# Graph attention on edges sorted by node: segmented maximum scans over tiles of 128, bf16 lookups, projection between the turns of the sort

**Profile.** The page is one execution under the profiler, slowest core; times in us unless marked ns, Lnnn a source line. Parts: engine busy times, 40 slices in busy tenths (PEclk is TensorE's granted clock), DMA queues, the critical chain, the costliest instruction groups (busy, mean ns, idle before and its releaser), DMA issues.

```text
span 5813.5 us, 110387 instructions
## 1 busy us (share of the span) xinstructions
PE 4455.3 (77%) x22407; PEld 3117.1 (54%) x22652; DVE 3763.0 (65%) x10105; ACT 2975.5 (51%) x11152; POOL 2717.6 (47%) x2859
## 2 busy tenths in 40 slices
PE   1221577999999999999999999999938009999910
PEld 1111244666666666666666666666628009999910
DVE  8688647777777777777777777777773312333333
ACT  1410225666666676667666676666622015555510
POOL 0000005666666666666666666666640660000067
PEclk9555787888888888888888888888865559999955
DMA  8000112332333333333333332337660222222245
GB/s 286 0 0 0 50 54 70 79 80 79 82 80 80 80 80 81 80 81 81 79 79 80 80 81 80 80 79 79 79 162 7 83 98 69 70 70 70 70 128 148
DMA packets 333322, 464.81 MB, mean 80 GB/s; under 512 B 123130, under 2 KB 255734, under 8 KB 333030
## 3 DMA queue, kind: packets, MB, share of 16 engines
q0 software_dynamic: 112512, 317.20, 23.2%
q1 hardware_dynamic: 206662, 133.88, 7.6%
q10 hardware_dynamic: 14112, 13.35, 0.7%
HBM read 357.25 MB, written 106.96 MB: 80 GB/s over the span
## 4 chain that ended last, share of the span: by engine, by line
PE 53%; POOL 16%; issue 13%; DVE 11%; ACT 3%; DMA 2%; ACTq 1%; POOLq 0%; DVEq 0%; SPq 0%
PE sums_ps L724 13%; POOL big L529 10%; PE zps L712 7%; PE zps L713 7%; PE zps L803 6%; PE sums_ps L822 6%; PE sums_ps L699 4%; PE tps L681 3%; DVE big L1116 3%; DVE big L1117 3%; POOL ring L604 3%; PE pps L688 2%; POOL routed_x L584 2%; POOL ring L539 2%; ACT big L846 1%
## 5 line engine op out<-in xcount | busy, mean ns | idle before, releaser
L529 POOL DMA_INDIRECT big<-hrows,big x1952 | 1962.5, 1005 | 1931.4 <-DMA hrows<-ring 873.5
L920 ACT ACTIVATE ring<-big,ring 128x64 f32<-128x64 f32 x5856 | 1442.6, 332 | 0.1
L724 PE MATMUL sums_ps<-ring 128*128 128x260 f32 x3904 | 1178.8, 452 | 1.6 <-DVE acc L1326 0.9
L1285 DVE TENSOR_REDUCE ring<-zps 128x2 f32<-128x1024 f32 x976 | 1147.3, 1217 | 43.9 <-issue 38.1
L724 PEld LDWEIGHTS sums_ps<-ring 128*128 128x128 f32 x3904 | 838.4, 227 | 220.0 <-issue 51.5
L712 PE MATMUL zps<-ring,head_sel 12*128 12x512 bf16 x1952 | 755.2, 387 | 64.7 <-issue 62.5
L713 PE MATMUL zps<-ring,big_ident 128*128 128x512 bf16 x1708 | 709.7, 416 | 0.0
L604 POOL DMA_INDIRECT ring<-routed_y,ring x196 | 193.6, 988 | 831.2 <-ACT ring L965 771.8
L910 ACT ACTIVATE ring<-tps 128x512 bf16<-128x512 f32 x488 | 291.3, 597 | 500.7 <-PE tps L681 500.7
L1326 DVE SCALAR_TENSOR_TENSOR acc<-acc,ring,sums_ps 128x65 f32 x1952 | 542.7, 278 | 5.5 <-PE sums_ps L724 4.8
L1274 DVE TENSOR_TENSOR ring<-iota_free,big 128x512 f32<-128x512 f32 x488 | 347.4, 712 | 281.1 <-PE sums_ps L724 274.1
(11 more groups left out here) (206 smaller groups left out, 5482.3 us busy)
## 6 DMA issues: line engine op xcount, KB each, us to landing
big<-hrows,big POOLq DMA_INDIRECT x1952
routed_x<-zero_row SPq DMA_DIRECT2D x1, 25984.0 KB, 79.3
ring<-routed_x SPq DMA_DIRECT2D x203, 128.0 KB, 2.0
routed_y<-ring SPq DMA_DIRECT2D x203, 128.0 KB, 1.7
hrows<-ring ACTq DMA_DIRECT2D x98, 133.0 KB, 1.9
out_dram<-ring SPq DMA_DIRECT2D x97, 128.0 KB, 1.7
ring<-in_x_dram SPq DMA_DIRECT2D x13, 896.0 KB, 5.1
big<-in_L_ffn_W_dram SPq DMA_DIRECT2D x2, 4096.0 KB, 23.4
```

The costliest lines, as they stand in the source:

```text
L529: nc.gpsimd.indirect_dma_start(rows[r][:, t * ROW:(t + 1) * ROW], None, hrows, bass.IndirectOffsetOnAxis(recs[r][:, 2 * t + 1:2 * t + 2], ...
L724: mm = nc.tensor.matmul(sums_ps[r2 % 2][:, 0:SUMS], onehot[r2][:, t * P:(t + 1) * P], msg[r2 % 2][:, t * SUMS:(t + 1) * SUMS], start=(t == ...
L920: ins = nc.scalar.activation(msg[r1 % 2][:, a:a + FEAT], rows[r1][:, t * ROW + h * FEAT:t * ROW + (h + 1) * FEAT], ACT.Copy, scale=msg[r1 ...
L1285: v.tensor_reduce(gmax[:, 2 * half:2 * half + 2], zps[:, half * 1024:(half + 1) * 1024].rearrange("p (h e) -> p h e", h=2), AX.X, ALU.max) ...
```

**Timings so far.**

| what | value |
|---|---|
| median of 3 runs | 5815.4 us (5808.73 to 5817.33) |
| the profiled execution's own time, and its span | 5815.35 us, 5813.5 us |
| busy share of the span | PE 77%, VectorE 65%, ScalarE 51%, GpSimd 47% |
| chain that ended last | PE 53%, POOL 16%, issue 13%, DVE 11% |
| gather L529 | 1952 of them, 1962.5 us busy, 1005 ns each |
| message L920 (128x64, ScalarE) | 5856, 1442.6 us busy, 332 ns each |
| sum L724 (128x260 f32, PE) | 3904 passes for 1952 sums, 1178.8 us busy |
| transpose L681 (128x128 f32, PE) | 1952, 398.9 us busy, 343 ns each |
| maxima L1285 (128x1024, VectorE) | 976, 1147.3 us busy, 1217 ns each |
| one-hot L1274 (128x512, VectorE) | 488, 347.4 us busy, 712 ns each |

**Computes.**

```python
# N=12500 nodes, D=256, E=200000 edges, 4 heads of 64; `src` names the node that collects
def gnn(x, edge, W, a_l, a_r):
    h = (x @ W).reshape(N, H, F)
    h_l = (a_l * h).sum(-1); h_r = (a_r * h).sum(-1)
    row, col = edge[0], edge[1]                       # src, dst
    e = leaky_relu(h_l[row] + h_r[col], 0.2)
    m = segment_max(e, row, num_segments=N)
    ex = exp(e - m[row])
    denom = segment_sum(ex, row, N)[row]
    msg = (ex / maximum(denom, 1e-16))[:, :, None] * h[col]
    return segment_sum(msg, row, N).reshape(N, H * F)

x = x + gnn(layernorm(x), stack([src, dst]), W, a_l, a_r)
x = x + ffn(layernorm(x))      # 8 experts, top 2, gelu, 256 -> 512 -> 256
return x
```

**Modification.** The sort covers 1664 columns, 13 blocks of 128 with no power of two. A bucket is padded to a multiple of 128 only, and the edge stage takes 208 batches of eight tiles. Each tile looks up the scores of its nodes by a one-hot matrix in bf16, from three bf16 pieces, at a bucket number loaded into a register on TensorE. The scores are transposed to 4 lanes x 1024 edges, and two segmented maximum scans on VectorE, one forward and one backward, give every edge the maximum of its segment inside the batch; only the sum that crosses a batch's start is faded. VectorE adds each tile's sums to its bucket, whose number it loads into a register. All messages are made on ScalarE. Segment borders and lanes are written to DRAM after the sort and read back as rows. Normalization and projection of x are spread over the runs of the sort, on TensorE and ScalarE; GpSimd clears the accumulator.

```diff
-GT = 4
-NG = (E + NT * (GE - 1)) // GE
-VB = 16
+VB = 13
+BT = 8
+NB = COLS // BT
+BE = BT * P
...
+def layer_steps():
+    left, out = NT + 2, []
+    for n in range(RUNS.count):
+        fit = (RUNS.steps[n] * 2.0 - 4.0) / 1.9
+        take = max(0, min(left, int(fit)))
...
 # sync: after the sort, through DRAM
+            sp.dma_start(lane_row.rearrange(by_row, v=VB, h=P), lane_bf.rearrange("p (v u) -> p v u", v=VB)).then_inc(s_lrow, 16)
+            sp.dma_start(seg_row[:, 1:COLS * P + 1].rearrange(by_row, v=VB, h=P), ...
+                sp.dma_start(into[:, 0:width], seg_row[0:1, k:k + COLS * P].rearrange("o (p c) -> (o p) c", p=SROWS)).then_inc(s_segin, 16)
+                sp.dma_start(batch_rows[:, j, 0:BE + 1], seg_now[:, j * BE:(j + 1) * BE + 1]).then_inc(s_batch, 16)
 # tensor
             for n in range(RUNS.count):
+                for t in LAYER[n]:
+                    layer_step(t)
...
+            def look_up(q, r):
...
+                for t in range(BT):
+                    b = pe.value_load(bucket_of[0:1, bass.ds(g * BT + t, 1)], min_val=0, max_val=NT - 1)
+                    mm = nc.tensor.matmul(look_ps[:, t * LP:(t + 1) * LP], spread[r1 % 2][:, t * P:(t + 1) * P],
+                                          pieces[:, bass.ds(b * LP, LP)], start=True, stop=True)
+                mm.then_inc(s_look, 1)
...
             def tick(q, r):
+                turn_e(q, r)
+                add_up(q, r, (0, 1))
+                look_up(q, r)
+                add_up(q, r, (2, 3, 4))
+                turn_max(q, r)
+                add_up(q, r, (5, 6, 7))
+                keep(q, r)
 # scalar
+                nc.scalar.activation(m[:, :, FEAT], e_arg[r % 2], ACT.Exp).then_inc(s_ex, 1)
+                nc.scalar.activation(fade_x[r % 2], fade[r % 2], ACT.Exp).then_inc(s_fadex, 1)
+                for t in range(BT):
+                    for h in range(HEADS):
+                        a = t * SUMS + h * HF1
+                        ins = nc.scalar.activation(msg[r % 2][:, a:a + FEAT], rows[r][...], ACT.Copy, scale=...)
+                    ins.then_inc(s_msg, 1)
+                    if t == 0:
+                        act.wait_ge(s_fadex, g + 1)
+                        nc.scalar.activation(fade_d[r % 2], ident[0:HEADS, 0:HEADS], ACT.Copy, scale=fade_x[r % 2]).then_inc(s_faded, 1)
 # vector
+            def maxima(q, r):
...
+                v.tensor_tensor_scan(high[s], segs[s][:, 0:BE], sums2[0:HEADS, :], high[1 - s][:, BE - 1:BE], ALU.add, ALU.max).then_inc(s_high, 1)
+                dve.wait_ge(s_high, g + 2)
...
+                v.tensor_tensor_scan(seg_max[:, ::-1], segs[s][:, BE:0:-1], high[s][:, ::-1], -BIG, ALU.add, ALU.max).then_inc(s_smax, 1)
...
+            def add(q, r, tiles):
...
+                for t in tiles:
+                    n = g * BT + t
+                    b = bucket(n)
+                    dve.wait_ge(s_sum, n + 1)
+                    a = acc[:, bass.ds(b * SUMS, SUMS)]
+                    v.tensor_tensor(a, a, zb[t % 4][:, 0:SUMS], ALU.add).then_inc(s_add, 1)
...
+            def fade_sums(q, r):
...
+                v.tensor_tensor(a, a, keep_ps.unsqueeze(2).to_broadcast([P, HEADS, HF1]), ALU.mult).then_inc(s_kept, 1)
             def tick(q, r):
+                scores(q, r)
+                spread_lanes(q, r)
+                one_hot(q, r)
+                add(q, r, (0, 1, 2))
+                maxima(q, r)
+                add(q, r, (3, 4, 5))
+                arguments(q, r)
+                add(q, r, (6, 7))
+                fade_sums(q, r)
```

More of the change, by code:

```diff
@@ L81, in turned, with upward, groups @@
         return n % 2 == 1
+    def upward(self, level, block):
+        if level >= TOP - 14 or block & 1:
+            return True
+        return self.upward(level + 1, block >> 1) if (block + 1) << level >= VB else False
     def sign(self, k, v, h):
-        if k == TOP:
-            return 1
-        return 1 if ((v * P + h) >> (k - 7)) & 1 else -1
+        if k >= 14:
+            return 1 if self.upward(k - 14, v >> (k - 14)) else -1
+        return 1 if (h >> (k - 7)) & 1 else -1
     def flips(self, n, half):
         k = self.phase(n)
-        cols = range(half * HALF, (half + 1) * HALF)
-        turn = [k <= TOP and self.sign(k - 1, c // P, c % P) != self.sign(k, c // P, c % P) for c in cols]
-        return [self.groups([c - cols[0] for c, t in zip(cols, turn) if t == want]) for want in (True, False)]
+        a, b, _ = HALVES[half]
+        turn = [k <= TOP and self.sign(k - 1, c // P, c % P) != self.sign(k, c // P, c % P) for c in range(a, b)]
+        return [self.groups([c for c, t in enumerate(turn) if t == want], b - a) for want in (True, False)]
     @staticmethod
-    def groups(cols):
+    def groups(cols, width):
         runs = []
@@ L234, in gnn_moe @@
         hst = [ring.carve(ROW) for _ in range(2)]
-        res = [ring.carve(HEADS) for _ in range(2)]
         ring.at = 0
[L238 to L250, removed]
+        lane_bc = [ring.carve(BE, BF16) for _ in range(2)]
+        segs = [ring.carve(SEGW, lanes=HEADS) for _ in range(2)]
+        high = [ring.carve(BE, lanes=HEADS) for _ in range(2)]
+        rest_at = ring.at
+        rest = [ring.carve(NT * HEADS) for _ in range(2)]
+        ring.at = rest_at
+        seg_max = ring.carve(BE, lanes=HEADS)
+        recs = [ring.carve(2 * BT) for _ in range(4)]
+        pieces = ring.carve(NT * LP, BF16)
+        first_lane = ring.carve(2, lanes=SROWS)
+        l_sum = ring.carve(BT * HEADS)
+        e_sum = ring.carve(BT * HEADS)
+        e_act = [ring.carve(BT * HEADS) for _ in range(2)]
+        e_arg = [ring.carve(BT * HEADS) for _ in range(2)]
+        fade = [ring.carve(1, lanes=HEADS) for _ in range(2)]
+        fade_x = [ring.carve(1, lanes=HEADS) for _ in range(2)]
+        fade_d = [ring.carve(HEADS, lanes=HEADS) for _ in range(2)]
         ring.at = 0
@@ L367, in ticks @@
         def ticks(eng, tick):
-            for g in range(-2, 4):
+            for g in range(-1, 4):
                 tick(g // 4, g % 4)
-            with eng.Fori(1, NG // 4 - 1) as q:
+            with eng.Fori(1, NB // 4 - 1) as q:
                 for r in range(4):
                     tick(q, r)
-            for g in range(NG - 4, NG + 3):
+            for g in range(NB - 4, NB + 1):
                 tick(g // 4, g % 4)
         def known(q, r, d):
-            return not isinstance(q, int) or 0 <= 4 * q + r + d < NG
+            return not isinstance(q, int) or 0 <= 4 * q + r + d < NB
         def eticks(tick):
@@ new lines, in _, with store_h @@
+            sp.dma_start(seg_row[:, COLS * P + 1:COLS * P + 2], zero_row[0:1, 0:1]).then_inc(s_guard, 16)
+            def store_h(t, s):
+                sp.wait_ge(s_hs, t + 1)
+                sp.dma_start(hrows[bass.ds(t * P, P), :], hst[s]).then_inc(s_hst[s], 16)
+            with sp.Fori(0, NT // 2) as i:
+                store_h(i * 2, 0)
+                store_h(i * 2 + 1, 1)
+            for s in range(2):
+                sp.wait_ge(s_hst[s], 16 * (NT // 2))
+            sp.wait_ge(s_xzero, 16)
@@ new lines, in _ @@
+            for g in range(2):
+                load_records(0, g, True)
+            sp.wait_ge(s_srow, 16)
+            sp.wait_ge(s_lrow, 16)
+            sp.wait_ge(s_guard, 32)
+            width = 2 * BE
+            for k, into in ((1, seg_now), (0, seg_prev)):
+                sp.dma_start(into[:, 0:width], seg_row[0:1, k:k + COLS * P].rearrange("o (p c) -> (o p) c", p=SROWS)).then_inc(s_segin, 16)
+                sp.dma_start(into[0:SROWS - 1, width:width + 1], seg_row[0:1, k + width:k + COLS * P].rearrange(
+                    "o (p c) -> (o p) c", c=width)[:, 0:1], allow_slow_non_contiguous=True).then_inc(s_segin, 16)
+                sp.dma_start(into[SROWS - 1:SROWS, width:width + 1], seg_row[0:1, k + COLS * P - 1 + k:k + COLS * P + k]).then_inc(s_segin, 16)
@@ new lines, in _ @@
+            sp.dma_start(first_lane, table[0:1, :].rearrange("o (p j c) -> (o p) j c", p=SROWS, j=2)[:, :, 0],
+                         allow_slow_non_contiguous=True).then_inc(s_first, 16)
+            sp.wait_ge(s_flag, 5)
+            batch_rows = seg_batch.rearrange("(p j) w -> p j w", j=2)
+            for j in range(2):
+                sp.dma_start(batch_rows[:, j, 0:BE + 1], seg_now[:, j * BE:(j + 1) * BE + 1]).then_inc(s_batch, 16)
+            sp.dma_start(batch_rows[:, :, BE + 1:SEGW], first_hot.rearrange("p (j w) -> p j w", j=2)).then_inc(s_batch, 16)
@@ L436, in _, with tick @@
+            def tick(q, r):
+                q2, r2, g2 = at(q, r, 2)
+                load_records(q2, r2, isinstance(q2, int) and g2 < 4)
+                load_rows(q, r)
             for g in range(4):
-                load_records(0, g)
-            with sp.Fori(1, NG // 4) as q:
+                tick(0, g)
+            with sp.Fori(1, NB // 4 - 1) as q:
                 for r in range(4):
-                    load_records(q, r)
-            sp.wait_ge(s_acc, NG)
```

(232 more changed lines are left out.)

747 lines of the change are left out of this document (282 added, 465 removed).

**Predicted.** The edge stage was taken to bound the kernel, by a VectorE-TensorE chain of 21.5 us a batch: about 4,470 us for 3,360, less 250 us saved outside, with a somewhat lower clock, gives 6,700 us; range 5,850 to 7,300 us.

**Effect.** The edit cost 12.0% of the run time.

The changed kernel takes 6,509.3 us (median of 4 runs, 6,508.5 to 6,517.6), against 5,816.4 us for the kernel before in the same runs: ratio 1.1197, 95% interval 1.1177 to 1.1216. Rows of the kernel before and of the experiments have their own numbers (in the first experiment lower by one, in the second some higher by three).

What follows compares the result with a forecast made beforehand.

Steps and rivals of the forecast that it cites:

- The batch: Edge stage: a chain through VectorE and TensorE takes 21.5 us a batch, about 4,470 us for the stage.
- From the scores to the third add's end: Edge-stage batch: VectorE's third add waits behind TensorE's transposes, two sums and eight lookups; 9.2 us to the third add.
- eight lookups: TensorE in each batch: each lookup loads a register from SBUF, estimated 0.6 us each, 4.8 us together.
- The scans: VectorE in each batch: two successive scans of 1,024 at 2.4 ns an element, 5.4 us with hand-over excluded.
- Turning the maxima, one sum, one add and the arguments: Edge-stage batch, after the scans: turned maxima, one sum, one add and arguments take 2.5 us.
- the exponentials, the first message, the kept factor and the fading: End of a batch: exponentials, first message and kept factor 2.4 us, fading 0.5, hand-overs 0.8.
- Gathers: GpSimd (POOL) in the edge stage: 15% fewer gathers, some 10 us a batch, not setting the pace.
- The clock: TensorE's granted clock, 0.88 before the change, falls somewhat.
- Outside the stage: Outside the edge stage: 250 us saved, with the projection, about 260 us, hidden under the sort.
- the sort's gain: Sort: 1,664 columns for 2,048 save perhaps 70 us, eaten again by slower turns and added DRAM round trips.
- The strongest way to the other side: Edge stage: overlapped 0.1 us loads and 1 ns scans give 14.5 us batches, kernel near 5,300 us; faster 0.19.

Runs made afterwards that it cites:

- the first experiment: TensorE's lookups take fixed buckets, so load no register there, against the changed kernel; 5,627.7 us, ratio 0.9657 to the kernel before.
- the second: Both scans run over the last 512 columns alone, the other maxima left at zero, against the changed kernel; 5,978.2 us.

**Why the forecast of 6,700 us, slower, was right, and which terms were off.**

**The main cause.** A batch is one chain that goes back and forth between VectorE, TensorE and ScalarE, 21.27 us long on average against 6.9 us (3,359 / 488) for a group of half as many edge slots before, and 208 of them outlast 488 groups by 1,067 us. The largest piece that a run took off it is the eight lookups on TensorE: each loads a bucket number into a register, in order, and once the loads no longer run beside other work there are 0.71 us of waiting ahead of 0.18 us of matmul, while VectorE's third add stands behind them. With the lookups on TensorE at fixed buckets, and so without these loads, the kernel took 5,627.7 us, 882 us less than 6,509.3 us and 3.4% less than before the change. With the same instructions and the lookups moved behind three sums, beside VectorE's scans, it took 5,719.1 us, 1.8% less than before the change. So it was not the amount of work that made the kernel slower than before, but the place of the loads on the chain. It is not the whole of the stage's loss: without the loads the stage still lasted 3,545 us, 186 us more than before the change; the kernel was faster all the same, since more was saved outside the stage than that. The run took the register out of the matmul's address along with the load; what the two cost apart was not tested.

**The batch: forecast 21.5 us, measured 21.27.** The path was right, around VectorE and TensorE and not through GpSimd; that the sum came out within 1% is in part luck, since terms were off both ways. The terms are read here from one batch of the trace, from 2516.93 to 2538.43 us. From the scores to the third add's end 9.2 us were forecast and 9.8 measured to the scans' start (2517.63 to 2527.45 us). The forecast set the eight transposes (2 us), two sums (1.2 us) and eight lookups (0.6 us each, from a 0.55 us gap behind a register load on VectorE, so 4.8 us) one behind the other, 8.0 us. In the trace the first load starts 0.8 us after the transposes do, and from it to the eighth lookup's start it is 7.06 us (medians of 207 batches), 0.89 us for each lookup; the transposes and the two sums run beside the first loads. So a lookup was priced too low by a third and the overlap was left out, and the two cancel: on TensorE the lookups still stand from 2520.9 to 2525.7 us, 4.8 us. The scans were put at 5.4 us and take 4.6: from 196 elements (626 ns) to 1,024 (2,328 ns) a scan grows by 2.06 ns an element, and not by the 2.4 that a guess of 0.16 us for the fixed part gave; the fixed part comes out as 0.22 us. With both scans halved the kernel took 5,978.2 us, so they lie on the chain too. Turning the maxima, one sum, one add and the arguments were put at 2.5 us and took 3.3 (2532.1 to 2535.4 us); a sum takes about 1.0 us there (six passes in 2.97 us), against 0.6 forecast. What remains, the exponentials, the first message, the kept factor and the fading, took 3.0 us (2535.4 to 2538.4) for 3.7 forecast with the hand-overs.

**Gathers: right.** They were forecast not to pace the stage. GpSimd's gathers waited 2,323 us until ScalarE's messages had released the rows, and GpSimd was busy 36% of the middle of the stage.

**The clock: right in direction.** The granted clock fell from 0.88 to 0.59 in the middle of the stage, so most of it lies at the lower level, 1.2 GHz, with TensorE busy 55% of that stretch and not 98%. It is not the main cause: with the lookups' loads gone it was still only 0.63 in the stage, and the kernel was faster than before the change. The 207 batches of the changed kernel's trace say the same. In 38 of them the eight transposes ran at the upper level (granted clock 0.95 and more) and took 1.04 us, in 122 at the lower (0.55 and less) and took 1.87 us; yet from the first reduction to the scans' start it was 10.40 us in the ones and 10.38 in the others (means): the register loads and not TensorE's clock set that stretch. The whole batch took 20.88 us for 21.21, which over 208 batches would be about 70 us. No batch ran near 0.88 throughout, so what that would be worth is not shown.

**Outside the stage: forecast 250 us saved, measured 363.5.** This term was mis-sized, and with 44 us from the stage (4,426 for 4,470) it is most of the distance between 6,700 and 6,509 us; the forecast's own sum, 5,815 + 1,110 - 250, is 6,675, and the step from there to 6,700 stands for the clock. The sort's last comparisons of the kernel before and of the kernel after, with what follows them on VectorE:

```profile
578.43 0.69 DVE L1117 TENSOR_TENSOR big<-big 128x512 f32<-128x512 f32 x1
...
905.99 1.23 DVE L1285 TENSOR_REDUCE ring<-zps 128x2 f32<-128x1024 f32 x1 [4.09 <-PE zps L713]
```

```profile
486.02 0.55 DVE L1203 TENSOR_TENSOR big<-big 128x384 f32<-128x384 f32 x1
...
520.13 2.29 DVE L1328 TENSOR_TENSOR big<-big 104x2049 f32<-104x2049 f32 x1 [22.33 <-DMA big<-seg_row]
...
534.98 0.49 DVE L1351 TENSOR_SCALAR big<-ring,iota_lane 128x1024 bf16<-128x1024 bf16 x1 [11.69 <-DMA ring<-lane_row]
...
542.50 0.26 DVE L1370 TENSOR_REDUCE ring<-tps 128x32 f32<-128x96 f32 x1 [7.03 <-PE tps L769]
```

From the sort's end to the first scores it is 56 us for 327: normalization, projection and clearing have gone from there, and two waits for DRAM (22.3 and 11.7 us) have come in, 271 us less in all. The sort itself, from its first comparison (61.8 us before, 100.4 after), takes 386 us for 517. It starts 39 us later, since the statistics of x, 30.5 us long, now come first. The forecast had written the sort's gain off against slower turns; 131 less 39 us of it stayed. Its columns fell by 19%, which alone would be 97 us; where the other 34 us come from was not tested.

**The strongest way to the other side, loads that hide behind matmuls at 0.1 us each and scans at 1 ns an element**, did not come about: some of the loads ran beside the transposes and the first sums, the others showed up as 0.71 us between matmuls of 0.18 us, and a scan grew by 2.06 ns an element. By the forecast's own terms that way led to about 5,220 us (208 x 14.5 = 3,016 for 3,360, and 250 less), not to the 5,300 that it gave; and a group before took 6.9 us where it said 6.8.

**What to carry to other kernels.**

Add up a software pipeline not only by engine but once around the loop: from a batch's first operation through every hand-over to the same operation of the next batch. Here a register load cost little while its engine was busy with earlier work (the first ones, beside transposes and sums) and 0.71 us ahead of each short matmul; put such a row where the engine would wait anyway, here beside the scans, which was worth 790 us by moving instructions alone. When no engine is busy for much more than half of the span and TensorE's clock has fallen, look for that loop first.

**What the runs showed of the hardware.**

- A register loaded from SBUF took 300 ns on TensorE's queue and 306 ns on VectorE's (medians), and the longer of the two register operations that go with it 0.15 and 0.19 us (the shorter about 0.05); on TensorE it was 0.89 us from one lookup to the next. The Trainium skill, page "Runtime: NRT & Kernel Launch", section "Instruction fetch mechanics", gives about 200 ns for a register, for loads from HBM at a kernel's launch; the loads here, from SBUF, were half as long again.

```profile
L1340 DVEq FUSED_REGOPS  x3522: 53/190/216, 552.0 to 4967.5; - x196
L1340 DVEq TENSOR_LOAD <-bucket_of x1872: 297/306/556, 551.4 to 4967.2; - x188
```

- A segmented scan over four lanes of 1,024 took 2.33 us; over 512 it took 1.26 us. A plain operation of 1,024 on 128 lanes, the one-hot, took 1.22 us.
- A gather on GpSimd took 0.95 us (median) and left 0.30 us to one right behind it in both kernels, with 64 GB/s moved as with 81.
